# Attention stage of a fused token, attention and expert kernel: the copy of normalised rows between the exponentials, and another order of VectorE's work

**Profiler page.** The page is one execution under the profiler, slowest core; times in us unless marked ns, Lnnn a source line. Parts: engine busy times, 40 slices in busy tenths (PEclk is TensorE's granted clock), DMA queues, the critical chain, the costliest instruction groups (busy, mean ns, idle before and its releaser), DMA issues.

```text
span 694.9 us, 28258 instructions
## 1 busy us (share of the span) xinstructions
PE 646.1 (93%) x9473; PEld 493.1 (71%) x9473; DVE 600.3 (86%) x1983; ACT 490.6 (71%) x1187; POOL 288.2 (41%) x571
## 2 busy tenths in 40 slices
PE   4599999999999999999998699999999999999996
PEld 3367676767767667676766477778877788777885
DVE  4578888888888888888885479999999999999997
ACT  0177888787788878788887567667776666776672
POOL 2436344343433434343355434444444444444410
PEclk9999999999999999999999689999999999999999
DMA  5211111111111111111100000000000000000001
GB/s 128 79 39 45 38 44 37 48 44 38 42 38 47 39 43 44 38 44 36 28 2 1 1 2 18 15 15 15 15 15 15 15 8 15 15 15 15 17 18 25
DMA packets 45410, 20.77 MB, mean 30 GB/s; under 512 B 40610, under 2 KB 41250, under 8 KB 45378
## 3 DMA queue, kind: packets, MB, share of 16 engines
q1 hardware_dynamic: 40626, 19.12, 11.2%
q10 hardware_dynamic: 4704, 1.10, 0.8%
q0 software_dynamic: 48, 0.13, 0.2%
HBM read 16.05 MB, written 4.29 MB: 29 GB/s over the span
## 4 chain that ended last, share of the span: by engine, by line
PE 73%; ACT 14%; issue 7%; DVE 2%; POOL 1%; DMA 1%; ACTq 0%; DVEq 0%; POOLq 0%
PE psO L663 17%; PE psS L505 9%; ACT prob L744 9%; PE psT L514 8%; PE psS L652 8%; PE psT L652 6%; PE psM L595 5%; PE psM L605 5%; PE psO L527 3%; ACT probT L752 3%; PE psM L676 3%; PE psM L539 3%; PE psM L551 2%; PE psM L565 2%; ACT xt L772 2%
## 5 line engine op out<-in xcount | busy, mean ns | idle before, releaser
L744 ACT ACTIVATE prob<-psS,nmax 128x128 f32<-128x128 f32 x512 | 139.8, 392 | 1.4 <-DVE nmax L912 1.4
L663 PEld LDWEIGHTS psO<-w_sb,hT 128*64 128x64 f32 x4096 | 124.8, 138 | 16.6 <-issue 11.2
L663 PE MATMUL psO<-w_sb,hT 128*64 128x64 f32 x4096 | 133.7, 224 | 0.8 <-DVE prod L993 0.8
L816 ACT ACTIVATE hT<-psS,b_sb 128x512 f32<-128x512 f32 x128 | 81.0, 687 | 65.8 <-PE psS L652 65.6
L912 DVE TENSOR_REDUCE nmax<-psS 128x4 f32<-128x512 f32 x128 | 85.0, 686 | 37.5 <-PE psS L505 37.3
L752 ACT COPY probT<-psT 128x512 f32<-128x512 f32 x128 | 79.7, 623 | 45.6 <-PE psT L514 45.6
L1003 DVE TENSOR_REDUCE yout<-prod 128x64 f32<-128x576 f32 x128 | 95.5, 747 | 0.1
L514 PE MATMUL psT<-ident,prob 128*128 128x128 f32 x512 | 84.3, 287 | 9.0 <-ACT prob L744 8.8
L993 DVE TENSOR_TENSOR prod<-psO,wfull 128x512 f32<-128x512 f32 x128 | 87.8, 687 | 2.5 <-PE psO L663 2.3
L527 PE MATMUL psO<-u,probT 128*64 128x65 f32 x2048 | 81.8, 227 | 3.9 <-DVE onorm L922 1.9
L527 PEld LDWEIGHTS psO<-u,probT 128*64 128x64 f32 x2048 | 68.4, 138 | 18.1 <-issue 8.0
(11 more groups left out here) (141 smaller groups left out, 1209.5 us busy)
## 6 DMA issues: line engine op xcount, KB each, us to landing
ids<-x_ids SPq DMA_DIRECT2D x32, 256.0 KB, 3.3
pe_rows<-table SPq DMA_DIRECT2D x128, 48.0 KB, 1.7
out<-yout SPq DMA_DIRECT2D x32, 128.0 KB, 2.0
qkv<-w_qkv ACTq DMA_DIRECT2D x2, 192.0 KB, 4.5
w_f<-w ACTq DMA_DIRECT2D x2, 128.0 KB
w_sb<-w ACTq DMA_DIRECT2D x1, 256.0 KB
table<-emb_tab SPq DMA_DIRECT2D x1, 96.0 KB, 4.7
x_int<-x_ids SPq DMA_DIRECT2D x1, 64.0 KB, 1.8
```

The lines of the kernel that those rows point to most:

```text
L663: last = pe.matmul(Y[b % 2][t:t + 64].rearrange("p (c e) -> p e c", e=E)[:, e, :], hT[r][:, e, tok + t:tok + t + 64], w2_sb[:, e, :], star ...
L744: last = act.activation(prob[q][:, 2 * p + r, :], S[r][:, (2 * q + p) * T:(2 * q + p + 1) * T], ACT.Exp, bias=nmax[r][:, q, p:p + 1])
L816: act.activation(hT[r][:, e, :], L[e % 4][:], ACT.Gelu, bias=b1_sb[:, e:e + 1]).then_inc(b_gelu, 1)
```

**Timings so far.**

- median of three runs: 696.66 us (694.46 to 697.06)
- profiled execution: 696.69 us, span 694.9 us, mean granted clock 0.986
- busy share of the span: TensorE 93%, VectorE 86%, ScalarE 71%, GpSimd 41%
- 121 to 225 us (attention stage), of 104 us: TensorE 98.95, VectorE 89.25, ScalarE 83.22, GpSimd 42.19 us busy; granted clock 1.00
- one exponential, L744: 392 ns, 512 of them
- one relation, L904: 400 ns, 128 of them
- one block of maxima, L912: 686 ns, 128 of them
- one division, L922: 692 ns, 64 of them

**Computes.**

```python
rel  = (ids_i == ids_j) * causal * masks;  A = rel / max(rel.sum(-2), 1)
pe   = emb_table[pos_index];  pe = pe / norm(pe over the tokens)
h    = einsum('bji,bjh->bih', A, pe @ W_in.T) + b_oah
x    = layernorm(h)
q, k, v = split(x @ w_qkv.T)                       # 4 heads of 64
h    = h + (softmax(q @ k.T / 8) @ v) @ w_out.T + b_out
x    = layernorm(layernorm(h)) * gamma + beta
w    = softmax(top2(x @ Wr + br)) spread over 8 experts
h    = h + sum_e w_e * (gelu(x @ W1[e] + b1[e]) @ W2[e] + b2[e])
```

**Modification.** On ScalarE `exps` gets a list of members, and the copy `take_normalised` of the next group moves from behind the second half of both sequences to between the first and the second sequence of that half. On VectorE `average` and the wait for it stand ahead of the first relation; the four relations stand one behind that wait, one between `statistics` and `aggregate` and two behind the later maxima (before: one ahead of the averages, one behind the division, one ahead of `aggregate`, one behind the maxima); the second division moves from behind the averages to behind `aggregate`. No instruction is added or removed.

```diff
--- before.py
+++ after.py
@@ -734,10 +734,10 @@
                 act.dma_start(b2_diag[b * E:b * E + E, b * C:b * C + C], b2).then_inc(s_ld_ffn, 16)
             act.wait_ge(s_fixed, 1)
 
-            def exps(pair, r):
+            def exps(pair, r, members=(0, 1)):
 
                 ge(act, s_nmax, 2 * pair + r + 1)
-                for q in range(2):
+                for q in members:
                     if r == 0:
                         ge(act, pe_t, 2 * pair + q - 1)
                     for p in range(2):
@@ -797,10 +797,11 @@
                     take_turned(4 * a - 1, 1)
                 if live(a):
                     exps(2 * a, 0)
-                    exps(2 * a, 1)
+                    exps(2 * a, 1, (0,))
                 if live(k - 1):
                     take_normalised(k - 1, opp)
                 if live(a):
+                    exps(2 * a, 1, (1,))
                     take_turned(4 * a, 0)
                 if live(k - 1):
                     take_keys(k - 1, opp)
@@ -1134,29 +1135,27 @@
                     scale_gathered(k, par)
                 if live(a):
                     maxima(2 * a, 1)
+                if live(k):
+                    average(k, par)
+                    statistics_ready(k)
                 if live(k + 1) and not at(k, 0):
                     relation(k + 1, opp, 0)
-                if live(k):
-                    average(k, par)
-                if live(a - 1):
-                    divide(2 * a - 1, 1)
-                if live(k):
-                    statistics_ready(k)
-                if live(k + 1) and not at(k, 0):
-                    relation(k + 1, opp, 1)
                 if live(k):
                     statistics(k, par)
                     statistics_done(k)
                 if live(k + 1) and not at(k, 0):
-                    relation(k + 1, opp, 2)
+                    relation(k + 1, opp, 1)
                 if live(k):
                     aggregate(k, par)
+                if live(a - 1):
+                    divide(2 * a - 1, 1)
                 if at(k, 1):
                     split_expert_weights()
                 if live(a):
                     maxima(2 * a + 1, 0)
                     maxima(2 * a + 1, 1)
                 if live(k + 1) and not at(k, 0):
+                    relation(k + 1, opp, 2)
                     relation(k + 1, opp, 3)
 
             def expert_step(k, par):
```

**Effect.** Change in run time: -1.4%.

| | before | with the change |
|---|---|---|
| median device time | 696.62 us (694.46 to 697.06) | 686.72 us (683.88 to 687.26) |
| profiled execution | 696.69 us, span 694.9 us | 683.88 us, span 682.1 us |
| one repetition of the attention stage | 11.01 us | 10.67 us |
| from the first to the last copy of normalised rows | 342.20 us | 330.87 us |
| busy share: TensorE, VectorE, ScalarE, GpSimd | 93%, 86%, 71%, 41% | 94%, 87%, 72%, 42% |

The ratio is 0.9859, with a 95% interval of 0.9827 to 0.9892: the kernel is 9.9 us faster, 7.5 to 12 us by the interval. The profiled execution with the change was the quickest of its four, so its span overstates the gain; the length of a repetition does not depend on that.

What follows compares the result with a forecast made beforehand. TensorE was taken to bound the attention stage, repeating every 11.0 us; 28 repetitions times 0.27 to 0.30 us, less small losses, gave about 7.5 us off 696.7: predicted 689.2 us, range 685.5 to 693.5.

Steps and rivals of the forecast that it cites:

- The copy, moved behind the sixth exponential, would end before TensorE is through with the first member's turned block: Attention stage, ScalarE: the copy of normalised rows should end near 159.8, before the turned block is done at 160.09.
- A gain of 0.27 us in each of 28 repetitions: Attention stage, TensorE: keys follow the turned block at once; 28 times 0.27 to 0.30 us is 7.5 to 8.4 us.
- Less a little lost at the ends of the stage: Ends of the attention stage: a little of the summed 7.5 to 8.4 us is lost, leaving about 7.5 us.
- The two exponentials behind the copy would be in time: ScalarE, attention stage: the two late exponentials end near 160.4, far ahead of the next products of their buffer at 161.3.
- ScalarE's copy of the first member's turned block would not be delayed: ScalarE, attention stage: the first member's copy is not delayed by the new order.
- VectorE gives no time and takes none: VectorE, attention stage: its reordered list neither adds to the gain nor reduces it.
- two relations leave the stretch ahead of the later maxima: VectorE: this frees about 0.7 us; 0.35 becomes a wait for the projection, some 0.15 a wait for the statistics' input.
- The moments of the layer norm were to come 1 us earlier: VectorE, attention stage: the moments come about 1 us earlier, but nobody on the path waits for them.
- The second division was to end before the scores are ready: VectorE: the second division would end by about 161.9, before the later maxima, which should start near 162.2.
- strongest way to the other side: Second division or the two relations behind the maxima make VectorE 0.4 us late per repetition: 701 us; slower given 0.04.

**Why the prediction was right, and which terms were off.**

**The main cause, shown.** The kernel is 9.9 us faster (0.9859 of the time) because TensorE no longer waits for ScalarE's copy of the normalised rows before it makes the keys. That copy used to stand behind eight exponentials and ended at 160.31, after TensorE had turned the first member's block (159.44 to 160.09). Behind six it ends inside the turned block's time. The attention stage repeats every 10.67 us instead of 11.01, and 30 repetitions with 0.34 us less each are 10.2 us. With this one move alone and VectorE's old order, the period was 10.67 us and the kernel took 686.28 us; with VectorE's new order alone the period was 11.00 us and the ratio 0.9984 [0.9965, 1.0003]. Two further places of the copy confirm the mechanism: behind the seventh exponential the period was 10.75 us, behind the fourth, where it holds up the sixth exponential and so the turned block, 11.16 us and 700.57 us.

**The copy, moved behind the sixth exponential, would end before TensorE is through with the first member's turned block: right.** With the change it ends at 155.53, the block at 155.83.

**A gain of 0.27 us in each of 28 repetitions: the term that was too small.** The prediction took the gain from the recorded wait of the matmuls on the copy (6.7 us in 25 waits), gave 0.27 to 0.34 us as its span, and summed with 0.27 to 0.30. The upper end was the true one. The wait in the list is counted from the modelled end of the turned block's matmuls, and the keys' matmuls can begin 0.07 us before that end once their input is there: with the change the turned block runs from 155.18 to 155.83 and the keys start at 155.76. Start to start, 0.92 us became 0.58 us, and that difference is exactly the period's. The count was short by two: over the last 28 of the 31 repetitions the gain is 9.52 us (307.54 to 298.02 us from the fourth copy to the last), and the second and the third gain it too (21.94 us before, 21.20 us with the change, from the second keys to the fourth).

**"Less a little lost at the ends of the stage": wrong in sign.** Nothing was lost there. From copy to copy the first three repetitions took 34.66 us before, 32.85 us with the change, and 33.25 us with the copy's move alone. These 1.81 us are 0.8 us more than three times 0.34 us. Most of that lies in the first repetition, and it does not come from the copy's place. From the first keys to the second it was 10.91 us before and 10.01 us with the change, but in both kernels the second keys waited last for VectorE's averages, not for the copy:

```profile
...
39.35 1.13 PE L595 MATMUL psM<-xt,m_w 64*128 64x512 f32 x4 [0.64 <-DVE resid L1093]
...
```

```profile
...
38.38 1.13 PE L595 MATMUL psM<-xt,m_w 64*128 64x512 f32 x4 [0.25 <-DVE resid L1094]
...
```

What differs is how early TensorE's matmuls became quick in the profiled execution: the four turned blocks of normalised rows ahead of the averages took 1.07 us at 36.19 before, and 0.66 us at 35.39 with the change. The granted clock does not explain it, as the profile gives it as 1.00 from 25 to 40 us in both, and one trace of each kernel does not show whether these 0.9 us come in every execution. With the copy's move alone they were 0.5 us, and there no engine's list differs from that of the kernel before until the first exponentials at 35.86.

Together 10.2 us in 30 repetitions and 0.9 us in the first make 11.1 of the 12.8 us between the two profiled executions. Another 1.3 us lie in the expert stage, whose code is the same (298.58 and 297.25 us, see the last section). The medians differ by 9.9 us, and each rests on four executions that spread over 2.6 and 3.4 us.

**The two exponentials behind the copy would be in time, and ScalarE's copy of the first member's turned block would not be delayed: right.** That copy starts 2.49 us after the first exponential, as before (2.48 us), and the two exponentials are done at 156.06, ahead of the next products into their buffer at 156.72.

**VectorE gives no time and takes none: right in sum, with its parts off.** With VectorE's new order alone the repetition changed by 0.01 us. The prediction let two relations leave the stretch ahead of the later maxima. The change takes out only one of 0.35 us: three stood there before, two do now. The moments of the layer norm were to come 1 us earlier; counted from the average's first instruction they came 0.44 us earlier (3.49 us before, 3.05 us with the new order alone). Most of the rest is the relation that stayed and a wait of 0.33 us of the first relation for the averages, which the second division used to fill and for which 0.15 us was allowed. The second division was to end before the scores are ready. For the same reasons it did not: with the new order alone it ended 0.13 us after them (151.25 and 151.12), and with the whole change, where the scores come earlier, 0.41 us after them (158.16 and 157.75), and the maxima start 0.33 us behind the scores. That was the danger which the prediction named as its strongest way to the other side. It costs nothing, because ScalarE is still copying a turned block: the next exponentials start 3.97 us after the copy of normalised rows with either order of VectorE.

**What to carry to other kernels.**

When two results of one engine feed two neighbouring steps of the bounding engine, order them by when each is needed, and stop where the second is hidden behind the first step: going further delays the first one and costs most of the second one's length (here 0.49 us per repetition for a copy of 0.61 us, against 0.34 us won at the right place). Size such a gain by the distance from the start of one step to the start of the next, less what the first step needs until the next can follow it, and not by the idle time in the list of waits, which can be short by the overlap of pipelined instructions. Being busy does not put an engine on the path: VectorE was busy 86% of the time, and reordering its list alone changed the repetition by 0.01 us.

**What the runs showed of the hardware.**

**Unchanged code took up to 3.8 us more or less, with the granted clock.** Between the attention and the expert stage TensorE stands idle several times (2.21 and 2.77 us at a time in the kernel with VectorE's new order alone, 2.40 and 2.49 us in the one with the copy's move alone). The granted clock falls there from its upper level, 2.4 GHz, to the lower one, 1.2 GHz, and returns after a time that differs from run to run. From the first matmul of the expert stage to the start of the last group of them it was 295.96 us in the former and 299.73 us in the latter, in the same code. Over the six profiled executions the length follows the mean granted clock of the stage's first 30 us: 295.96 us at 0.91, 297.25 at 0.83, 298.46 at 0.81, 298.58 at 0.80, and 299.63 and 299.73 at 0.71. The stretches of 10 us at the start of the expert stage, first of the former, then of the latter (the number behind POOL's busy time, fifth in the row, is the granted clock; 1.00 is the upper level, and 0.50 the lower level throughout):

```profile
...
390.00:400.00 10.00, 7.05 (x34) 4.74 (x33) 4.15 (x15) 5.47 (x10) 5.56 (x12) 0.72 0.00 0
400.00:410.00 10.00, 9.83 (x167) 7.66 (x169) 9.37 (x34) 7.65 (x15) 5.05 (x10) 1.00 0.01 2
...
```

```profile
...
380.00:390.00 10.00, 7.26 (x31) 4.59 (x29) 3.72 (x14) 5.67 (x11) 5.57 (x12) 0.50 0.00 0
390.00:400.00 10.00, 9.91 (x99) 7.45 (x99) 6.58 (x23) 5.81 (x12) 4.01 (x9) 0.66 0.01 2
...
```

In the former the first matmul of the stage is at 389.96, and 10 us later the clock is full; in the latter it is at 379.18, and the clock is still at 0.66 on average from 390 to 400. The Trainium skill, "TensorE: Matmul & The Clock Gate", section "What's actually happening", says that the gate knows only these two levels. By that the values in between are averages over time; the rows agree with it but cannot prove it. For comparing two versions it means that the length of a steady repetition, which differs by at most 0.01 us in the steady part of each trace, says more than the span of one execution, which is uncertain by microseconds.

**VectorE's short instructions take longer beside GpSimd's.** The five subtractions and products of one normalisation took 1.62 us in the kernel with the copy's move alone, where two of GpSimd's additions (0.46 us each, at 159.90 and 160.55) fell into them, and 1.34 us with the full change, where one did. In the first 360 us of the six traces, none of the 304 such instructions that ran with no GpSimd instruction beside them took over 0.31 us; of the 641 that had one beside them the longest took 0.90 us. VectorE's busy time over the whole span was 607.3 us with the copy's move alone and 591.1 us with the full change, for the same 1983 instructions, and 12.2 us of the difference lie in these instructions (55.3 and 43.1 us). The Trainium skill, "SBUF — State Buffer", section "Who interferes with whom", says that VectorE and GpSimd share a pair of ports, and that where a VectorE instruction runs in the mode that uses both of its ports, whichever engine issues first holds the shared pair for its whole instruction. That fits the rows, but no run here isolated it. It was off the chain: both kernels repeat every 10.67 us.
